# Tile 1's two transfers move from SP's queue to a queue of ACT's

### What is the reference?

```python
wh = jnp.clip(white_features @ W_ft.T, 0.0, 1.0)
bh = jnp.clip(black_features @ W_ft.T, 0.0, 1.0)
x = jnp.concatenate([wh, bh], axis=1)
x = jax.nn.relu(x @ W1.T + b1)
x = jax.nn.relu(x @ W2.T + b2)
return (x @ W3.T + b3) * side_to_move[:, None]
```

### Which lines change?

ACT issues tile 1's two transfers ahead of its first rounding; SP issues tile 0's two and goes on with tile 2. Semaphores, buffers and sizes stay the same.

```diff
         @block.sync
         def _(sync):
-            for s, arrivals in enumerate(ARRIVALS):
-                for i, cols in enumerate(arrivals):
-                    sync.dma_start(raw[:, s, cols], packed_v[:, s, cols]).then_inc(piece_loaded[s][i], 16)
+            for i, cols in enumerate(ARRIVALS[0]):
+                sync.dma_start(raw[:, 0, cols], packed_v[:, 0, cols]).then_inc(piece_loaded[0][i], 16)
             for s in range(len(ARRIVALS), RAW_RING):
                 sync.dma_start(raw[:, s, :], packed_v[:, s, :]).then_inc(raw_loaded[s], 16)
...
             def split_high(t, cols):
                 nc.scalar.activation(high[:, t % RING, cols], raw[:, t % RAW_RING, cols],
                                      ACT.Copy).then_inc(high_ready, 1)
+
+
+            for i, cols in enumerate(ARRIVALS[1]):
+                act.dma_start(raw[:, 1, cols], packed_v[:, 1, cols]).then_inc(piece_loaded[1][i], 16)
 
             for s in range(RING):
                 for i, cols in enumerate(PIECES[s]):
```

### What does the profiler show before the change?

One profiled execution on the slowest core, in us unless ns is written; L12 is line 12 of the kernel. 1 busy time (PEld: TensorE's weight loads), 2 busy tenths in 40 slices (PEclk: granted clock), 3 DMA queues, 4 the chain that ended last, 5 costly groups with the idle time before them and its releaser, 6 DMA issues.

```text
span 113.4 us, 1440 instructions
## 1 busy us (share of the span) xinstructions
PE 110.2 (97%) x519; PEld 89.8 (79%) x519; DVE 103.1 (91%) x137; ACT 76.2 (67%) x76; POOL 19.9 (18%) x34
## 2 busy tenths in 40 slices
PE   5999999999999999999999999999999999999992
PEld 2698888888888888888888888888888888887870
DVE  0659799999999999999999999999999999979862
ACT  4436787589889944999905999999905999310000
POOL 2000000000006800037300038238100033000600
PEclk9999999999999999999999999999999999999999
DMA  3999999999999999999999999999997009900000
GB/s 84 312 368 406 421 422 419 410 417 415 410 417 415 365 278 288 354 410 414 281 291 301 417 421 412 278 291 311 321 264 151 11 7 166 194 3 6 0 0 1
DMA packets 8014, 31.63 MB, mean 279 GB/s; under 512 B 1328, under 2 KB 1336, under 8 KB 8008
## 3 DMA queue, kind: packets, MB, share of 16 engines
q1 hardware_dynamic: 6056, 26.22, 58.2%
q0 software_dynamic: 1952, 5.33, 24.3%
HBM read 31.54 MB, written 0.00 MB: 278 GB/s over the span
## 4 chain that ended last, share of the span: by engine, by line
PE 97%; DVE 1%; issue 0%
PE acc L480 49%; PE p L522 7%; PE p L523 7%; PE p L521 7%; PE acc L523 5%; PE acc L522 5%; PE acc L521 5%; PE acc L575 4%; PE acc L476 2%; PE p L474 1%; PE p L575 1%; PE p L588 1%; PE p L621 0%; PE p L595 0%; PE p L626 0%
## 5 line engine op out<-in xcount | busy, mean ns | idle before, releaser
L283 ACT ACTIVATE high<-raw 128x1280 fp32r<-128x1280 f32 (+3 forms) x46 | 44.6, 1000 | 8.1 <-DMA raw<-packed 8.1
L329 DVE TENSOR_TENSOR low<-raw,high 128x1280 fp32r<-128x1280 f32 (+3 forms) x36 | 32.9, 948 | 2.7 <-ACT high L283 2.1
L309 ACT ACTIVATE sums_high<-sums 128x1280 fp32r<-128x1280 f32 x18 | 22.4, 1268 | 12.4 <-DVE sums L356 11.3
L398 DVE TENSOR_TENSOR sums_low<-sums,sums_high 128x1280 fp32r<-128x1280 f32 x18 | 25.9, 1481 | 0.0
L480 PE MATMUL acc<-high 128*128 128x512 f32 (+1 forms) x84 | 25.8, 389 | 0.0
L480 PE MATMUL acc<-high,low 128*128 128x512 f32 (+1 forms) x84 | 25.5, 385 | 0.0
L480 PE MATMUL acc<-low,high 128*128 128x512 f32 (+1 forms) x84 | 25.4, 385 | 0.0
L267 POOL DMA_DIRECT2D low<-packed x10 | 9.1, 907 | 76.3 <-ACT low L298 76.3
L480 PEld LDWEIGHTS acc<-high 128*128 128x128 f32 x84 | 16.1, 198 | 3.5 <-DVE high L376 0.6
L480 PEld LDWEIGHTS acc<-high,low 128*128 128x128 f32 x84 | 16.0, 195 | 3.0
L480 PEld LDWEIGHTS acc<-low,high 128*128 128x128 f32 x84 | 16.0, 195 | 3.0
(11 more groups left out here) (83 smaller groups left out, 122.5 us busy)
## 6 DMA issues: line engine op xcount, KB each, us to landing
raw<-packed SPq DMA_DIRECT2D x38, 640.0 KB, 16.6
low<-packed POOLq DMA_DIRECT2D x10, 512.0 KB, 10.0
raw<-packed SPq DMA_DIRECT2D x2, 384.0 KB, 4.5
raw<-packed SPq DMA_DIRECT2D x2, 256.0 KB, 3.6
w_sb<-w1t POOLq DMA_DIRECT2D x1, 64.0 KB, 11.3
w_diag<-w2t POOLq DMA_DIRECT2D x4, 4.0 KB, 10.5
w_diag<-w3t POOLq DMA_DIRECT2D x4, 0.1 KB, 10.3
b_col<-b POOLq DMA_DIRECT2D x4, 0.1 KB, 10.3
```

What stands on the lines that cost most here:

```text
L283: nc.scalar.activation(high[:, t % RING, cols], raw[:, t % RAW_RING, cols], ACT.Copy).then_inc(high_ready, 1)
L309: nc.scalar.activation(sums_high[:, b, cols], sums[:, cols], ACT.Copy).then_inc(sums_high_ready, 1)
L329: nc.vector.tensor_tensor(low[:, s, cols], raw[:, t % RAW_RING, cols], high[:, s, cols].bitcast(f32), ALU.subtract).then_inc(low_ready, 1)
L398: nc.vector.tensor_tensor(sums_low[:, b, cols], sums[:, cols], sums_high[:, b, cols].bitcast(f32), ALU.subtract).then_inc(sums_low_ready, 1)
```

### What were the times without the change?

| what | value |
|---|---|
| median of 3 runs | 115.02 us |
| the profiled execution: its time / its span in the profile | 115.27 us / 113.4 us |
| PE busy | 110.2 us, 97% of the span |
| DVE, ACT, POOL busy | 103.1, 76.2, 19.9 us |
| PE in the chain that ended last | 97% |
| DMA, mean over the span | 279 GB/s |

### What was expected?

Tile 0's arrival was taken to bound the start, TensorE everything behind it. A 1.16 us wait, less some for ACT's later start, left about 1.0 us: 115.02 + 1.0 = 116.0 us, range 115.0 to 117.3 us.

### What happened to the run time?

The edit cost 1.8% of the run time.

| | before | after |
|---|---|---|
| median of 6 runs each | 115.13 us (114.79 to 115.49) | 117.28 us (116.97 to 117.63) |
| ratio, 95% interval | | 1.0185 (1.0162 to 1.0208) |
| the profiled execution: time / span | 115.27 / 113.4 us | 117.52 / 115.7 us |
| PE in the chain that ended last | 97% | 92% |
| DMA in that chain | none | 5% |

A forecast was written before the change was run, and what follows sets the result against it.

The forecast's parts named there:

- TensorE bounds all behind the first tile, and tile 1's earlier arrival saves nothing: From 4.36 us on TensorE alone is the chain; tile 1, needed at 8.27 us inside its unbroken run, saves nothing earlier.
- The two queues share evenly: At the start, tile 1's 0.66 MB travel beside tile 0's, two queues evenly sharing transfers already at 385 GB/s.
- The first piece 0.7 us later: Tile 0's first piece, 0.26 MB, lands 0.26/0.385 = 0.7 us later under even sharing.
- The wait falls at the second half of white, 1.16 us: Tile 0's second piece lands 1.7 us later, at 6.16 us, rounded at 6.63 us, 1.16 us after TensorE wanted it.
- A wait could cost more: At the first tile TensorE works at half pace; an interruption may keep it slow for longer; no size given.
- ScalarE's table load stays ahead of its issues and holds tile 1 back, the strongest way to no loss: At the start, a 1.28 us load puts tile 1 behind most of tile 0; slack hides the rest, giving 115.0 us.

### Why was the prediction right about the direction and wrong about the size?

The main cause of the 2.15 us: tile 1's bytes travelled beside tile 0's, so tile 0 landed 1.35 us (first piece) and 2.26 us (second piece) later, and TensorE took up the second half of tile 0's white features 1.72 us later (7.19 against 5.47 us). The wait also went with a longer stretch at TensorE's half pace, another 0.61 us until tile 1. Together that is the 2.33 us by which tile 1 began late, and the span grew by 2.3 us.

**TensorE bounds all behind the first tile, and tile 1's earlier arrival saves nothing: right.** Before, the chain of waits was TensorE without a break from 4.36 to 25 us, and TensorE is 97% of the whole chain; after, it goes from a transfer (1.20 to 6.70 us) through one rounding to TensorE, and no idle time behind tile 1 took the lag back.

**The two queues share evenly: right, roughly.** From 3 to 5 us ACT's queue moved 0.46 MB and SP's 0.35, where SP's alone had moved 0.64. That it is the bytes was shown: with only 32 KB on ACT's queue at the same moments, the kernel took 115.15 us against 115.07, and tile 0 was rounded from 3.58 and 4.63 us on, instead of 3.49 and 4.46.

**The first piece 0.7 us later: too small.** It came 1.35 us later, and 1.13 in a second trace of the change. The sum divided the piece's own 0.26 MB by the rate of 385 GB/s. But more than the piece had moved when the last of its 128 packets of 2 KB had: at 3.11 us in the trace of the kernel before, by when 0.5 x (61 + 135 + 416) + 0.11 x 385 = 348 KB had moved in all. In the kernel after that packet came at 4.36 us, by when 0.5 x (74 + 90 + 274 + 365 + 404) + 0.36 x 426 = 757 KB had moved. So what had to move by then more than doubled, and the sum should have put another 348 KB in place of another 0.26 MB: at 385 GB/s that is 0.9 us. The slower start comes on top: by 3.5 us the kernel after had moved 96 KB less than the kernel before (402 against 498 KB), 0.25 us at the same rate. By this estimate that is 1.15 of the 1.35 us. It does not carry over to the run with only the first 256 KB of tile 1 on ACT's queue, where 0.26 MB beside tile 0 and as slow a start (398 KB by 3.5 us) would make 0.94 us and 1.29 were measured; so the size of the delay is not fully accounted for.

**The wait falls at the second half of white, 1.16 us: the place was largely wrong, and the size too small.** The second piece itself came 2.26 us later in one trace and 1.83 in the other, against 1.7 forecast, and TensorE took up that half 1.72 and 1.28 us later. Most of this had been lost at the first half, where the sum counted no wait: its first product began at 5.40 us instead of 4.05, 1.35 us later (1.12 in the second trace), and only 0.37 and 0.16 us were added at the second half. With only the first 256 KB of tile 1 beside tile 0, TensorE did not wait for the second piece at all, and the kernel still took 116.88 us against 115.24, because the first piece came at 4.78 us.

**"A wait could cost more", at half pace: named, but given no term. This is the step that failed most.** At half pace two products of 256 columns take 0.43 us from start to start, and 0.23 us later on (the rows that the prediction points at print the lengths, 0.63 and 0.40 us). In the two traces of the change TensorE's full pace came near 9.9 and 10.4 us instead of 7.1 (two products of 512 columns in 0.85 us until then, in 0.46 us behind it); from the second half of white to tile 1 it needed 3.41 and 3.87 us instead of 2.80. That is 0.6 to 1.1 us, up to half of the loss. With three more products of zeros in front, the changed kernel took 115.92 us instead of some 117.3, so about 1.3 us hang on the pace (part of it a pace that the kernel before lacks as well: it needed 2.80 us from the second half of white to tile 1, against 2.21 with ten products of zeros): with the second half of white taken up at 6.65 us, against 6.75 in a trace of the change, tile 1 began at 8.86 us against 10.62. The Trainium skill, "TensorE: Matmul & The Clock Gate", section "What's actually happening", says that the throttled state is the default and that activity releases it; the traces agree as far as the three traces with a gap of about 1 us behind the seven products of zeros have the full pace last, at 9.4 to 10.4 us.

The gap alone does not forecast the moment. With the same seven products of zeros and no gap the full pace came at 7.1 us in the kernel before, at 5.9 us with 32 KB on the second queue, and before 4.3 us in the kernel in which ACT issued tile 1 only behind its first rounding. The kernel before with four products of zeros idled 1.29 us ahead of the first tile and still got its full pace near 7.5 us in its trace; its 115.57 us against 115.07 are not put down to pace by that trace, in which tile 0 landed 0.31 us late and the pace cost 0.1 us. So the split of the 2.15 us into 1.3 to 1.7 us of waiting and 0.6 to 1.1 us of pace is what two traces of the change show against one of the kernel before; why the pace came when it did is not settled.

**ScalarE's table load stays ahead of its issues and holds tile 1 back, the strongest way to no loss: did not happen.** The load began at 1.64 us, behind them, so both queues started together. It ended at 2.92 us, ahead of any rounding, and cost nothing.

### What carries over to other kernels?

A second queue brought no second stretch of bandwidth here: what was issued beside the transfer that everything waits for took about half of it (0.46 MB beside 0.35 from 3 to 5 us), so let the first tile travel alone and put later tiles behind it on the same queue. When forecasting a landing under sharing, count all the bytes that have moved by the piece's last packet (here 348 KB before the change), not the piece's own 0.26 MB, and expect more than that: here the transfers also started more slowly. Where TensorE is filled with products of zeros up to the first tile, try more of them when that tile comes later: here three more took back some 1.3 of the 2.15 us.

### What did the runs show of the hardware that was not expected?

- The stretches of the profile do not show the slow start of TensorE's clock. They print a granted clock of 1.00 from the start of the kernel before, though two products of 256 columns took 0.43 us at 5.47 us and 0.23 us at 8.27. The clock records in the traces explain it: the first one begins only at 7.07 us in the kernel before and at 9.85 and 10.41 us in the two traces of the change, each during the product in which the pace doubles, and the stretches ahead of it, for which there is no record, are printed as 1.00. That the slow start is the lower clock is borne out by the kernel that issued tile 1 only behind ACT's first rounding. There the record shows a drop behind a long idle time (in each stretch: busy time of PE, PEld, DVE, ACT and POOL, then granted clock, DMA share, GB/s):

```profile
8.60:12.90 4.30, 0.19 (x1) 0.01 (x1) 0.50 (x2) 0.42 (x1) 0.00 (x0) 0.76 1.02 401
12.90:15.30 2.40, 1.62 (x6) 1.35 (x6) 0.55 (x2) 0.38 (x2) 0.00 (x0) 0.50 1.02 422
15.30:20.90 5.60, 5.51 (x16) 4.65 (x17) 5.37 (x11) 5.60 (x9) 0.00 (x0) 0.50 1.02 419
```

  TensorE had done next to nothing (0.19 of 4.30 us); the clock then stood at 0.50, the 1.2 GHz level, beyond 20.9 us. Two products of 256 columns took 0.43 us from start to start at that level, as long as in the slow start:

```profile
13.49 0.63 PE L483 MATMUL acc<-high,low 128*128 128x256 f32 x2
13.92 0.63 PE L483 MATMUL acc<-low,high 128*128 128x256 f32 x2
```

- A transfer issued on an idle second queue did not start at once. In that same kernel ACT issued tile 1's transfers from 3.68 us on, none of their packets moved between 4.1 and 6.9 us while SP was issuing whole tiles, ACT's two issues took 2.23 us instead of 0.88, and its 256 KB landed 8.7 us after their issue.
